# A fourth place for exps, tables moved, and turned rows handled one tile later in the second attention of a four-stage block

## The chip, the cores and the metric

One Trainium2 chip, 8 NeuronCores, the same program on each, one batch element of the input per core. The cores don't talk to each other. The metric is the device time of one execution in microseconds, on the slowest core.

## What is computed

```python
x = x + attn_a(layernorm(x))   # 16 heads, softmax(q k) summed over keys, times v of the query
x = x + ffn(layernorm(x))      # 8 experts, top 2, and a shared expert
x = x + attn_b(layernorm(x))   # this case's stage
x = x + ffn(layernorm(x))

# attn_b, for n = 2048 tokens, 16 query heads, one key/value head of 64
k, v = xn @ Wkv;  a learned null key and value are put in front
sim = q k^T / 8 + bias[head, i - j]        # the bias comes from a small network
sim = where(j > i, -max, sim)              # causal
out = softmax(sim) @ v                     # per head
return layernorm(out @ Wo) * out_ln_g + out_ln_b
```

## The kernel before

The kernel is written in raw instructions with hand-placed semaphores: one program for each engine, in `tensor_prog`, `vector_prog`, `scalar_prog`, `gpsimd_prog` and `sync_prog`. The order on each engine is the order in the code, and `wait_ge` holds an engine until a semaphore has a value. The stages follow each other: first attention, feed-forward, second attention (`tensor_attn_b`, `scalar_attn_b`, `vector_attn_b`, `gpsimd_attn_b`), feed-forward. The change lies in the second attention and in the layer norm at its end.

**The second attention** goes over 32 pairs `g` of two heads: `c = g // 8` is one of four blocks of 512 queries, `p = g % 8` the pair of heads. Since it is causal, a pair has `4 * (c + 1)` tiles of 128 keys: 4, 8, 12 or 16. In the last four of them only queries from `lead(g, t)` = 0, 128, 256, 384 on are computed, so these tiles get narrower. `r` counts tiles over all pairs, `n` counts slots: tiles and, in the first pair of each quarter, one slot for the null key behind tile 0. `TILE0[g]` and `SLOT0[g]` are where a pair begins.

A tile's work goes over three engines:

- TensorE: `scores` (L1280 to L1299) writes 128 x 2 x 512 scores into one of two banks of psA (`sbank(n)`) and waits for exp `n - 2`.
- ScalarE: the exp (L1531) writes them as bf16 into a ring of three places, `ering[:, r % 3]`, and waits for multiplication `r - 3`.
- VectorE: the multiplication (L2049) with the exponential of the bias and the mask, out of a table in `arA` (`ebv`), into a ring of four places, `pring`.
- TensorE: `values` (L1301 to L1321), three slots behind the scores, adds the products with v into a bank of psB (`obank(g)`, two banks, by `g % 2`). Tile 0 of a pair waits for `b_ocp >= g - 1`: the copy out of the same bank, two pairs back.

When a pair is done, VectorE normalises it (`normalize`: a reciprocal, L2019, and a product, L2024) behind the multiplication of tile 2 of the next pair, TensorE turns the rows (`turn`, four transposes, L1328), and VectorE copies them to `optT` (`output`, L2033). The places of these steps are three dictionaries:

```python
    NORM_AT = {TILE0[g_] + 2: g_ - 1 for g_ in range(1, NGEN)}
    COPY_AT = {TILE0[g_] + 4: g_ - 1 for g_ in range(1, NGEN)}
    TURN_AT = {TILE0[g_] + 5: g_ - 1 for g_ in range(1, NGEN)}
```

In TensorE's loop the turn stands behind the scores of its tile and ahead of the values of three slots before. For a pair of four tiles, `TILE0[g] + 4` and `+ 5` are tiles 0 and 1 of the next pair.

**Tables.** The table of a pair is loaded from DRAM (`TBLh`) with a transfer on SyncE's queue (L689) into a region of 8192 elements of `arA` that is used as a ring of 8, 4, 2, 2 places of 1024, 2048, 3072, 4096 elements (`EBRING`, `EBN`, `eb_span`). A transfer waits until the last pair whose table overlaps the new one is multiplied (`eb_last`, on `b_mul`). SyncE takes them in order.

**Shift row.** `out_ln_b` is added to each of the 16 tiles of the residual `stream` by an accumulating transfer on POOL's queue (L905), all issued one behind the other when the attention begins. VectorE waits for all 16 before the projection (`d_outb`).

**The projection** (L1349 on) has 16 tiles of 128 tokens. Per tile: TensorE's product with Wo (16 matmuls, L1354) into one of three banks, ScalarE's two passes for the sum and the sum of squares (L1549, L1554) and the root (`rstd`, L1537, L1540), VectorE's variance (`variance`, L2065 and L2068, for the next tile, two instructions on 128 x 1), scaling with the mean taken off (L2080, which frees the bank), scaling and addition to `stream` (L2087), and then the statistics of the next layer norm (`end_stats`, L587, L588, L591). That layer norm goes on with ScalarE (`end_rstd`, L598, L600, L603), POOL's normalisation (`end_norm`, L609, reads `stream`), TensorE's transposes (`end_transpose`, L617), ScalarE's copy (`end_copy`, L623), and TensorE's gate product (`end_gate`, L630). ScalarE takes `end_rstd` two tiles and `end_copy` four tiles behind its passes; TensorE takes the transposes three and the gates four tiles behind its product.

Of the kernel before, what the change touches and what calls it, by code (L numbers as in the profile page):

```python
# [15 lines left out]
NLT = 16  # L16
# [19 lines left out]
def build_nc():  # L36
# [99 lines left out]
    arC = sbuf("arC", [128, 10240], BF16)  # L136
    arD = sbuf("arD", [128, 6144], BF16)
    xn_tok = sbuf("xn_tok", [128, 2, 1024], BF16)
# [189 lines left out]
    ering = cb(arC, 6144, [3, 2, 512])  # L328
# [97 lines left out]
    NGEN = 32  # L426
# [4 lines left out]
    SLOT0, TILE0 = [0], [0]  # L431
# [16 lines left out]
    COPY_AT = {TILE0[g_] + 4: g_ - 1 for g_ in range(1, NGEN)}  # L448
    TURN_AT = {TILE0[g_] + 5: g_ - 1 for g_ in range(1, NGEN)}
# [28 lines left out]
    EBN = [512, 1024, 1536, 2048]  # L478
    EBRING = [8, 4, 2, 2]

    def eb_span(g):
        c, p = g // 8, g % 8
        o = (p % EBRING[c]) * 2 * EBN[c]
        return o, o + 2 * EBN[c]
# [409 lines left out]
    def gpsimd_attn_b(e):  # L894

        e.wait_ge(sm["b_qev"], 32)
        e.wait_ge(sm["b_vrev"], 4)
        e.wait_ge(sm["b_kev"], 4)
        e.dma_start(wores, WoM.rearrange("a p c -> p a c")
                    ).then_inc(sm["d_wo"], 16)  # L900
        e.dma_start(outg_b, OutLnG.broadcast_to([128, D])
                    ).then_inc(sm["d_outln"], 16)
        for lt in range(NLT):
            e.wait_ge(sm["ln_norm"], 33 + lt)
            e.dma_start(stream[:, lt, :], OutLnB.broadcast_to([128, D]),  # L905
                        accum_op=Alu.add).then_inc(sm["d_outb"], 16)
        for lt in range(NLT):
            end_norm(e, 3, lt, lt)
# [334 lines left out]
    def tensor_attn_b(e):  # L1243
# [103 lines left out]
        for s in range(NLT + 4):  # L1347
# [11 lines left out]
            if s >= 4:  # L1359
                end_gate(e, 3, s - 4, s - 4)  # L1360
            if 3 <= s < NLT + 3:
                end_transpose(e, 3, s - 3, s - 3)
# [131 lines left out]
    def scalar_attn_b(e):  # L1494
# [22 lines left out]
        for g in range(NGEN):  # L1517
            c = g // 8
            for n, t, r in slots(g):
# [7 lines left out]
                else:  # L1527
                    a = lead(g, t)
                    if r >= 3:
                        e.wait_ge(sm["b_mul"], r - 2)  # L1530
                    e.activation(ering[:, r % 3, :, a:512],  # L1531
# [11 lines left out]
        for lt in range(NLT):  # L1543
            if lt >= 4:
                end_copy(e, 3, lt - 4, lt - 4)
# [13 lines left out]
            if lt >= 2:  # L1559
                end_rstd(e, 3, lt - 2, lt - 2)  # L1560
        rstd(NLT - 1)
        for lt in range(NLT - 2, NLT):
            end_copy(e, 3, lt - 2, lt - 2)
            end_rstd(e, 3, lt, lt)
# [418 lines left out]
    def vector_attn_b(e):  # L1983
# [53 lines left out]
        for g in range(NGEN):  # L2037
# [3 lines left out]
            for n, t, r in slots(g):  # L2041
# [5 lines left out]
                if r >= 4:  # L2047
                    e.wait_ge(sm["b_av"], r - 3)
                e.tensor_tensor(pring[:, r % 4, :, a:512],  # L2049
                                ering[:, r % 3, :, a:512],  # L2050
# [186 lines left out]
```

## Time and profile before

| | us |
|---|---|
| median of 3 runs | 1895.87 (1871.99 to 1928.09) |
| the profiled execution | 1844.99 |
| its span, slowest core (core 1) | 1843.4 |
| the other cores' spans | 1794.5 to 1829.4 |
| PE, DVE, ACT, POOL busy in the span | 1508.2, 1186.8, 1093.0, 443.9 |

The profile is of core 1 and of one execution; its instructions have a start and a duration. PE is TensorE, PEld its weight loads, DVE VectorE, ACT ScalarE, SP SyncE. In brackets stands how long an engine was idle ahead of an instruction, and which instruction of which engine and line ended that. A row with x4 is four instructions of one line in a row.

### The profile page before, as it was taken

The page shows a single profiled execution, that of the slowest core. Times are in us where ns is not written, and L with a number is a line of the kernel's source. Part 1 is how long each engine was busy: PE and PEld are TensorE (multiplying, and loading weights), DVE is VectorE, ACT ScalarE, POOL GpSimd, SP SyncE. Part 2 cuts the span into 40 slices and gives each one's busy share as a digit, 9 for nine tenths or more (in the row PEclk, how much of TensorE's full clock was granted, in tenths as well). Part 3 has the DMA queues.
Part 4 walks back from the last instruction along what each step waited for, and adds up shares of the span by engine and source line. Part 5 has one row for each costly group of instructions (what it writes and reads, how often), then busy time and mean ns, then how long its engine had stood idle before and what let it go on. Part 6 is the DMA issues. An engine that isn't in the chain of part 4 may idle for free.

```text
span 1843.4 us, 35407 instructions; the slowest of 8 cores (1794.5 to 1843.4 us)
## 1 busy us (share of the span) xinstructions
PE 1508.2 (82%) x11723; PEld 722.4 (39%) x11723; DVE 1186.8 (64%) x1709; ACT 1093.0 (59%) x1885; POOL 443.9 (24%) x455
## 2 busy tenths in 40 slices
PE   3899998899878987887898897777878869888871
PEld 2322222222212233455563444444444434655620
DVE  5588988988858776433337727776776975333348
ACT  2698998999999824112122657898996752222200
POOL 4200000000000021555544722000000214555442
PEclk9898898998888997988998999999999979898985
DMA  7755424414705921879865629732220125687789
GB/s 205 128 82 69 54 39 69 63 30 63 111 16 145 112 85 59 279 233 312 256 212 183 194 70 193 169 70 82 69 71 7 53 81 198 224 297 241 261 254 330
DMA packets 85726, 261.41 MB, mean 142 GB/s; under 512 B 24078, under 2 KB 28430, under 8 KB 77360
## 3 DMA queue, kind: packets, MB, share of 16 engines
q0 software_dynamic: 49376, 151.94, 36.2%
q1 hardware_dynamic: 33776, 98.81, 16.1%
q10 hardware_dynamic: 2400, 8.40, 1.1%
q8 instruction: 102, 1.67, 0.4%
q14 instruction: 72, 0.59, 0.1%
HBM read 339.59 MB, written 76.62 MB: 226 GB/s over the span
## 4 chain that ended last, share of the span: by engine, by line
PE 34%; ACT 24%; issue 18%; DVE 13%; DMA 6%; POOL 2%; another core or an unknown queue 1%; ACTq 1%; DVEq 0%; SPq 0%; POOLq 0%
ACT arD L1455 8%; ACT arC L1531 7%; PE psB L1157 6%; PE psA L1143 6%; PE psA L1120 3%; ACT arC L1461 3%; ACT xn_tok L1461 3%; PE psA L1223 2%; DMA xnT<-w_b,widx 2%; DMA arA<-ys,arC 2%; DMA arC<-w_b,widx 2%; PE psB L953 1%; PE psA L1039 1%; PE psA L1131 1%; PE psB L1311 1%
## 5 line engine op out<-in xcount | busy, mean ns | idle before, releaser
L1488 ACT ACTIVATE arD<-psA,b1all 128x128 bf16<-128x128 f32 x312 | 89.2, 368 | 348.7 <-PE psA L1143 218.9
L1531 ACT ACTIVATE arC<-psA 128x1024 bf16<-128x1024 f32 (+1 forms) x320 | 262.3, 907 | 31.9 <-PE psA L1297 18.2
L1917 DVE COPY arA<-psB 128x1024 f32<-128x1024 f32 x78 | 95.5, 1225 | 236.5 <-PE psB L1157 199.5
L2049 DVE TENSOR_TENSOR arD<-arC,arA 128x1024 bf16<-128x1024 bf16 (+1 forms) x320 | 189.8, 609 | 79.0 <-ACT arC L1531 69.0
L953 PE MATMUL psB<-xnT,arC 128*128 128x512 bf16 x768 | 220.2, 395 | 3.9 <-DVE xnT L580 2.9
L1455 ACT ACTIVATE arD<-psA 128x1024 bf16<-128x1024 f32 x171 | 182.1, 1065 | 14.0 <-PE psA L1043 13.0
L1742 DVE TENSOR_REDUCE Sa<-xn_tok 128x1 f32<-128x1024 f32 x128 | 155.4, 1214 | 41.7 <-ACT xn_tok L1461 39.8
L1742 DVE TENSOR_REDUCE Sa<-arC 128x1 f32<-128x1024 f32 x128 | 155.5, 1215 | 30.9 <-ACT arC L1461 28.1
L1297 PE MATMUL psA<-arA,arC 64*128 64x512 bf16 (+3 forms) x640 | 116.4, 355 | 46.4 <-ACT arC L1531 41.9
L1039 PE MATMUL psA<-arA 64*128 64x512 bf16 x342 | 140.4, 414 | 14.6 <-ACT arD L1455 6.1
L609 POOL TENSOR_SCALAR arA<-stream,Sa 128x1024 bf16<-128x1024 f32 x24 | 28.6, 1193 | 432.7 <-ACT Sa L603 432.7
L1143 PE MATMUL psA<-arA,xnT 128*128 128x128 bf16 x1664 | 111.2, 224 | 26.0 <-issue 17.6
L1311 PE MATMUL psB<-arC,arD 128*128 128x65 bf16 x2176 | 122.8, 196 | 7.5 <-DVE arD L2049 4.7
L1043 PE MATMUL psA<-arB 64*128 64x512 bf16 x299 | 122.6, 414 | 0.0
L1157 PE MATMUL psB<-xnT,arD 128*128 128x512 bf16 x416 | 110.0, 408 | 11.7 <-issue 9.6
L1143 PEld LDWEIGHTS psA<-arA,xnT 128*128 128x128 bf16 x1664 | 100.5, 101 | 31.6 <-issue 30.5
L1311 PEld LDWEIGHTS psB<-arC,arD 128*128 128x128 bf16 x2176 | 86.1, 98 | 65.7 <-issue 60.3
L1455 ACT ACTIVATE arD<-psB 128x1024 bf16<-128x1024 f32 x85 | 90.4, 1064 | 6.5 <-PE psB L1043 5.7
L953 PEld LDWEIGHTS psB<-xnT,arC 128*128 128x128 bf16 x768 | 55.3, 99 | 99.0 <-issue 72.4
L1461 ACT ACTIVATE arC<-psA 128x1024 f32<-128x1024 f32 x85 | 90.8, 1069 | 5.0 <-PE psA L1043 4.2
L1461 ACT ACTIVATE xn_tok<-psA 128x1024 f32<-128x1024 f32 x86 | 91.3, 1061 | 2.9 <-PE psA L1043 2.5
L837 POOL DMA_INDIRECT arA<-xn,arC x78 | 83.0, 1064 | 32.3 <-issue 25.5
(360 smaller groups left out, 2875.3 us busy)
## 6 DMA issues: line engine op xcount, KB each, us to landing
ys<-arA SPq DMA_DIRECT2D x78, 512.0 KB
stream<-x SPq DMA_DIRECT2D x32, 512.0 KB, 12.7
w_b<-W_t POOLq DMA_DIRECT2D x16, 1024.0 KB, 18.5
stream<-out_ln_b POOLq DMA_DIRECT2D x16, 512.0 KB, 48.5
arA<-tbl SPq DMA_DIRECT2D x8, 1024.0 KB, 5.8
out<-stream ACTq DMA_DIRECT2D x16, 512.0 KB
arC<-w_inT_t POOLq DMA_DIRECT2D x24, 256.0 KB, 4.7
xn<-arA SPq DMA_DIRECT2D x24, 256.0 KB, 2.3
```

Source lines behind the costliest of these rows:

```text
L953: mm = e.matmul(ps, wring[:, j % 6, kk, :], xnT[:, kk, ts(lsub, 512)], start=(kk == 0), stop=(kk == 7))
L1039: e.matmul(abank(2 * v + h)[:, 0:512], qkb[own, p % 2, 0, ts(qt)], qkb[own, p % 2, 1, ts(2 * half, 512)], start=True, stop=True)
L1043: e.matmul(abank(2 * v + h)[:, 512:1024], qswap(p)[other, ts(qt)], kswap(p)[other, ts(half, 512)], start=True, stop=True).then_inc(sm["a_q ...
L1143: mm = e.matmul(psA[:, (j % 2) * 512 + m * 128: (j % 2) * 512 + m * 128 + 128], w1r[j % 3][:, o:o + 128], xT[:, j % 2, k, :], start=(k == ...
L1157: mm = e.matmul(psB[:, (j % 2) * 1024 + dc * 512: (j % 2) * 1024 + dc * 512 + 512], hd[:, j % 2, hc, :], w2r[j % 3][:, o:o + 512], start=( ...
L1297: mm = e.matmul(sbank(n)[:, h, a:512], kT[64 * h:64 * h + 64, ts(t)], qT[64 * h:64 * h + 64, p, c * 512 + a:c * 512 + 512], start=True, st ...
L1311: mm = e.matmul(obank(g)[:, i, 65 * h:65 * h + 65], pring[:, r % 4, h, ts(i)], vA[:, t, 0:65], start=(t == 0 and h == 0 and i % 2 == 0), s ...
L1455: e.activation(escr, abank(u), AF.Exp, bias=-CSTAB, scale=0.125, accum_out=Sa[:, p % 2, col:col + 1]).then_inc(sm["a_exp"], 1)
L1461: e.activation(esum[v % 2], abank(u), AF.Exp, bias=-CSTAB, scale=0.125).then_inc(sm["a_exp"], 1)
L1531: e.activation(ering[:, r % 3, :, a:512], sbank(n)[:, :, a:512], AF.Exp, bias=-CSTAB, scale=0.125).then_inc(sm["b_exp"], 1)
L1742: e.tensor_reduce(Sa[:, p % 2, col:col + 1], esum[v % 2], axis=AX, op=Alu.add).then_inc(sm["a_red"], 1)
L2049: e.tensor_tensor(pring[:, r % 4, :, a:512], ering[:, r % 3, :, a:512], ebv(g, x0, 512 - a), Alu.mult).then_inc(sm["b_mul"], 1)
```

## The change

- The fourth place for exps is the second half of `xn_tok`, which is free in this stage. The exp waits for multiplication `r - 4` in place of `r - 3`.
- Turn and copy of a pair's rows stand one tile later, at tiles 6 and 5 of the next pair.
- With 12 tiles a pair, odd pairs' tables lie at 5120 in place of 3072.
- Each of the 16 transfers of the shift row waits for the end of a pair, pair 11 for the first to pair 26 for the last.
- In the projection ScalarE takes `end_rstd` three and `end_copy` five tiles behind its passes, TensorE transposes four and gates five tiles behind its product, with one step more at the end.

```diff
--- before.py
+++ after.py
@@ -325,7 +325,8 @@
     outg_b = cb(arC, 0, [1024])
     kT = cb(arC, 2048, [2048])
     vA = cb(arC, 4096, [16, 128])
-    ering = cb(arC, 6144, [3, 2, 512])
+    eslot = [cb(arC, 6144 + 1024 * i, [2, 512]) for i in range(3)] + [
+        xn_tok[:, 1, :].rearrange("p (h x) -> p h x", h=2)]
     vtmp = cb(arC, 9216, [4, 64])
     nkz = cb(arC, 9472, [8, 16])
     flip = cb(arC, 9856, [128])
@@ -445,8 +446,8 @@
 
     SLOTS = [(g_, t, r) for g_ in range(NGEN) for n, t, r in slots(g_)]
     NORM_AT = {TILE0[g_] + 2: g_ - 1 for g_ in range(1, NGEN)}
-    COPY_AT = {TILE0[g_] + 4: g_ - 1 for g_ in range(1, NGEN)}
-    TURN_AT = {TILE0[g_] + 5: g_ - 1 for g_ in range(1, NGEN)}
+    COPY_AT = {TILE0[g_] + 5: g_ - 1 for g_ in range(1, NGEN)}
+    TURN_AT = {TILE0[g_] + 6: g_ - 1 for g_ in range(1, NGEN)}
 
     KV_AT = {7: (0, 0), 9: (0, 2), 12: (1, 0), 14: (1, 2)}
 
@@ -480,7 +481,7 @@
 
     def eb_span(g):
         c, p = g // 8, g % 8
-        o = (p % EBRING[c]) * 2 * EBN[c]
+        o = (p % EBRING[c]) * (5120 if c == 2 else 2 * EBN[c])
         return o, o + 2 * EBN[c]
 
     def eb_last(g):
@@ -902,6 +903,7 @@
                     ).then_inc(sm["d_outln"], 16)
         for lt in range(NLT):
             e.wait_ge(sm["ln_norm"], 33 + lt)
+            e.wait_ge(sm["b_mul"], TILE0[12 + lt])
             e.dma_start(stream[:, lt, :], OutLnB.broadcast_to([128, D]),
                         accum_op=Alu.add).then_inc(sm["d_outb"], 16)
         for lt in range(NLT):
@@ -1344,7 +1346,7 @@
 
         e.wait_ge(sm["d_wo"], 16)
         e.wait_ge(sm["b_exp"], SLOT0[NGEN])
-        for s in range(NLT + 4):
+        for s in range(NLT + 5):
             if s < NLT:
                 e.wait_ge(sm["b_ocp"], (24, 24, NGEN - 1, NGEN)[min(s, 3)])
                 if s >= 3:
@@ -1356,10 +1358,10 @@
                                       wores[:, i, ts(dc, 512)],
                                       start=(i == 0), stop=(i == 7))
                 mm.then_inc(sm["b_oproj"], 1)
-            if s >= 4:
-                end_gate(e, 3, s - 4, s - 4)
-            if 3 <= s < NLT + 3:
-                end_transpose(e, 3, s - 3, s - 3)
+            if s >= 5:
+                end_gate(e, 3, s - 5, s - 5)
+            if 4 <= s < NLT + 4:
+                end_transpose(e, 3, s - 4, s - 4)
 
 
     def scalar_prog(e):
@@ -1526,9 +1528,9 @@
                                  ).then_inc(sm["b_exp"], 1)
                 else:
                     a = lead(g, t)
-                    if r >= 3:
-                        e.wait_ge(sm["b_mul"], r - 2)
-                    e.activation(ering[:, r % 3, :, a:512],
+                    if r >= 4:
+                        e.wait_ge(sm["b_mul"], r - 3)
+                    e.activation(eslot[r % 4][:, :, a:512],
                                  sbank(n)[:, :, a:512], AF.Exp, bias=-CSTAB,
                                  scale=0.125).then_inc(sm["b_exp"], 1)
 
@@ -1541,8 +1543,8 @@
                          scale=-0.5).then_inc(sm["b_rstd"], 1)
 
         for lt in range(NLT):
-            if lt >= 4:
-                end_copy(e, 3, lt - 4, lt - 4)
+            if lt >= 5:
+                end_copy(e, 3, lt - 5, lt - 5)
             e.wait_ge(sm["b_oproj"], lt + 1)
             if lt > 0:
                 e.wait_ge(sm["b_sumsq"], 2 * lt - 1)
@@ -1556,12 +1558,12 @@
                          ).then_inc(sm["b_sumsq"], 1)
             if lt > 0:
                 rstd(lt - 1)
-            if lt >= 2:
-                end_rstd(e, 3, lt - 2, lt - 2)
+            if lt >= 3:
+                end_rstd(e, 3, lt - 3, lt - 3)
         rstd(NLT - 1)
-        for lt in range(NLT - 2, NLT):
-            end_copy(e, 3, lt - 2, lt - 2)
-            end_rstd(e, 3, lt, lt)
+        for lt in range(NLT, NLT + 3):
+            end_copy(e, 3, lt - 5, lt - 5)
+            end_rstd(e, 3, lt - 3, lt - 3)
         for lt in range(NLT - 2, NLT):
             end_copy(e, 3, lt, lt)
 
@@ -2047,7 +2049,7 @@
                 if r >= 4:
                     e.wait_ge(sm["b_av"], r - 3)
                 e.tensor_tensor(pring[:, r % 4, :, a:512],
-                                ering[:, r % 3, :, a:512],
+                                eslot[r % 4][:, :, a:512],
                                 ebv(g, x0, 512 - a), Alu.mult
                                 ).then_inc(sm["b_mul"], 1)
                 if r in NORM_AT:
```

## Rows read from the trace of the kernel before

**Rows 1.** Busy us of each engine in a stretch (x instructions), PEclk, DMA, GB/s

```profile
1294.00:1404.00 110.00, 87.43 (x1201) 51.44 (x1198) 83.78 (x144) 104.32 (x122) 0.00 (x0) 0.99 0.19 59
1415.00:1486.00 71.00, 59.34 (x409) 29.52 (x408) 64.05 (x92) 50.96 (x132) 14.32 (x12) 1.00 0.12 45
```

The engines stand in the order PE, PEld, DVE, ACT, POOL.

**Rows 2.** Waits of 1103 to 1404 us: total, times, longest

```profile
ACT arC L1531 <- PE psA L1297: 18.2, 21, 5.1
...
ACT arC L1531 <- DVE arD L2049: 12.3, 37, 0.7
```

**Rows 3.** Timeline at the start of pair 24: start, duration, instruction, idle before

```profile
1287.95 1.90 DVE L2049 TENSOR_TENSOR arD<-arC,arA 128x1024 bf16<-128x1024 bf16 x3 [7.12 <-DMA arA<-tbl]
...
1290.52 2.96 ACT L1531 ACTIVATE arC<-psA 128x1024 bf16<-128x1024 f32 x3 [5.15 <-PE psA L1297]
1293.98 8.31 ACT L1531 ACTIVATE arC<-psA 128x1024 bf16<-128x1024 f32 x10 [0.51 <-PE psA L1297]
```

**Rows 4.** Landing: all tables (L689), shift row (L905), the two tables at 1281 us

```profile
DMA to landing us min/median/max: 4.1/5.8/14.1
...
DMA to landing us min/median/max: 26.7/48.5/66.8
...
arA<-tbl SPq DMA_DIRECT2D x2, 1024.0 KB, 7.5
```

**Rows 5.** Timeline of two pairs of 12 tiles, then one of 8 tiles

```profile
1220.73 0.38 PE L1328 MATMUL psB<-identb,arD 128*128 128x128 bf16 x4 [0.54 <-DVE arD L2024]
...
1221.84 4.47 ACT L1531 ACTIVATE arC<-psA 128x1024 bf16<-128x1024 f32 x6 [0.35 <-DVE arD L2049]
...
1232.55 4.47 ACT L1531 ACTIVATE arC<-psA 128x1024 bf16<-128x1024 f32 x6 [0.35 <-DVE arD L2049]
...
1170.02 0.90 ACT L1531 ACTIVATE arC<-psA 128x512 bf16<-128x512 f32 x2 [0.46 <-PE psA L1297]
```

**Rows 6.** Timeline of a pair of 4 tiles

```profile
1127.42 0.69 DVE L2049 TENSOR_TENSOR arD<-arC,arA 128x1024 bf16<-128x1024 bf16 x1 [0.44 <-ACT arC L1531]
...
1128.03 0.42 DVE L2033 COPY xnT<-psB 128x512 bf16<-128x512 bf16 x1
...
1128.37 0.88 DVE L2049 TENSOR_TENSOR arD<-arC,arA 128x768 bf16<-128x768 bf16 x2
...
1128.70 0.40 PE L1311 MATMUL psB<-arC,arD 128*128 128x65 bf16 x8 [0.37 <-DVE xnT L2033]
...
1129.81 2.64 ACT L1531 ACTIVATE arC<-psA 128x1024 bf16<-128x1024 f32 x4 [0.94 <-PE psA L1297]
```

**Rows 7.** Timeline of a tile of the projection, and L2065 over the kernel

```profile
1448.01 0.21 DVE L591 BATCH_NORM_AGGREGATE lnmv<-bnst 128x2 f32<-128x12 f32 x1
...
1448.31 0.30 ACT L598 ACTIVATE Sa<-lnmv,epsb 128x1 f32<-128x1 f32 x1 [1.34 <-DVE lnmv L591]
...
1449.07 1.19 POOL L609 TENSOR_SCALAR arA<-stream,Sa 128x1024 bf16<-128x1024 f32 x1 [4.14 <-ACT Sa L603]
1449.31 0.96 DVE L2065 TENSOR_TENSOR lnb<-lnb 128x1 f32<-128x1 f32 x1
1449.71 1.02 ACT L1549 ACTIVATE arA<-psB 128x1024 f32<-128x1024 f32 x1
...
1451.13 3.62 PE L1354 MATMUL psA<-arB,xnT 128*128 128x512 bf16 x16
...
1452.10 0.20 ACT L1540 ACTIVATE lnb<-lnb 128x1 f32<-128x1 f32 x1
...
1453.34 0.21 DVE L591 BATCH_NORM_AGGREGATE lnmv<-bnst 128x2 f32<-128x12 f32 x1
...
L2065 DVE TENSOR_TENSOR lnb<-lnb x16: 151/962/991, 1414.5 to 1492.3; 128x1 f32<-128x1 f32 x16
```

The last row gives the shortest, median and longest duration in ns.

**Rows 8.** Timeline at the end of the first attention, POOL and VectorE

```profile
704.81 1.19 POOL L609 TENSOR_SCALAR xn_tok<-stream,Sa 128x1024 bf16<-128x1024 f32 x1 [2.43 <-ACT Sa L603]
...
705.24 0.69 DVE L587 BATCH_NORM_STATS2 bnst<-stream 128x6 f32<-128x512 f32 x1
```

## The prediction

> **What bounds the kernel now.** The diff touches the second attention (1103 to 1404 us) and the output projection behind it (1405 to 1506 us), so I read first the busy table by stretch there. In a stretch of the long pairs ScalarE is busy 104.32 of 110 us and VectorE 83.78: the exps are the bound. In the projection VectorE is busy 64.05 of 71 us, ScalarE 50.96 [rows 1]. Then the list of waits for the attention: ScalarE's exps waited 18.2 us for the scores and 12.3 us for a free place, some 30 us in all [rows 2]. The timeline then showed four places where these and VectorE's losses arise; each is a part below. The 32 pairs come in four groups of 8, c = 0 to 3, with 4, 8, 12, 16 tiles a pair; t is a tile's number in its pair.
>
> **Tables.** The first pair of c = 3 (pair 24) multiplies with a table that overlaps that of pair 23, so its 1 MB transfer was released only when pair 23 was done. VectorE sat 7.12 us for it, and ScalarE 5.15 us, then 0.51 us more while TensorE ran slowly behind the pause [rows 3]. With pair 17, 19, 21, 23 moved up by 2048 elements, pair 24's table overlaps only pair 22's. It is released one pair earlier, and has the length of pair 23 to land: pairs of 12 tiles follow each other at 1232.55 - 1221.84 = 10.7 us [rows 5], 10.3 once a stop is gone (below). Two such tables together landed in a median of 7.5 us [rows 4], so nothing is left to wait for: minus 5.15 + 0.51 = 5.7 us. What is given up: pair 17's table now waits for pair 15 and not 14, and still has a whole pair. No other pair waited for a table in the trace, and it is not late anywhere else. Bounds: 0 (a new wait of the same size) to minus 7.1.
>
> **Shift row.** Its 16 accumulating transfers ran together at the start, and the last landed 66.8 us after its issue [rows 4]: about 75 us from first issue to last landing, so 4.7 us each. Now one starts at each of 16 pair ends. They are read only after the attention, and the last is released at the end of pair 26, some 70 us before that. POOL's queue has nothing else behind them until the projection. Value 0; where it could cost is rival 4.
>
> **Fourth place and later turn, c = 2 and 3.** In each long pair ScalarE stops twice. The first stop, 0.35 us at 1221.84, is named a wait for the multiplication, but TensorE is as late: it waited 0.54 us for the normalised rows before the turn at 1220.73, then did turn, values and the scores of tile 6, which were done only just before that exp [rows 5]. So neither edit alone would remove it. With the turn behind the scores of tile 6 these scores wait only for exp 4 and are done before exp 5 ends; with four places exp 6 needs only multiplication 2; the turn finds its rows ready. Back-to-back exps overlap by 0.10 us, so the stop costs 0.45. Fifteen such stops (one is inside the table's pause): minus 6.6 us (14.7 stops' worth, as some are shorter). The second stop (0.29 us, before a pair's tile 0) comes from the three narrow tiles, where an exp is shorter than TensorE's work for a slot and only two banks hold scores; it stays. Bounds: 0 to minus 7.5.
>
> **c = 1.** Here tile 6 is already narrow. The stop of 0.46 us before it [rows 5] goes, but the turn, some 0.2 us of TensorE, moves in among the narrow tiles, where TensorE is last, and values 3 now wait for a multiplication. By hand from the same pair's times tile 0 of the next pair starts 0.2 us earlier: 7 pairs, minus 1.4 us (0 to minus 3).
>
> **c = 0: here the change costs.** A pair of four tiles takes 2.64 + 0.94 = 3.58 us, and the chain is: exp 0, its multiplication (1127.42, 0.69), the copy of the turned rows of two pairs back (1128.03, 0.42), which frees the bank for values 0 (1128.70), behind which the next pair's first scores are queued [rows 6]. The copy is put one tile later on VectorE: multiplication 1 comes ahead of it, and that must wait for exp 1. Exp 1 (768 wide, about 0.80) ends 0.7 us after exp 0; adding 0.18 for the semaphore, multiplication 1 starts 0.1 us later than the copy did, and takes half of the pair of 0.88, say 0.48. So the copy, values, scores and next exp come 0.57 us later in every pair: 6 pairs, plus 3.4 us. Pair 8 pays more: the slot of the null key lies between its tiles 0 and 1, so the copy waits for an exp that comes two slots on, and scores 3 are queued behind values 0. From exp 1's start, by the same rows: 1.02 + 0.18, 0.61 to the copy (1127.42 to 1128.03), 0.67 to the values, 1.11 to the next exp = 3.6 us to exp 3, where 1.9 (two exps back to back) was enough: plus 1.7 us. Together plus 5.1 (0 to plus 7). The fourth place can't hide it, since the scores themselves are late.
>
> **Projection.** One tile takes 1453.34 - 1448.01 = 5.33 us on VectorE, without idle time [rows 7]. It starts with a loop: the statistics of a tile (1448.01) release ScalarE's root at 1448.31, which had waited 1.34 us for them; this releases POOL's normalisation at 1449.07 (1.19 us); and VectorE's tiny product at 1449.31 takes 0.96 us, until POOL has ended. Alone it takes 0.151, the shortest of the line, whose median is 962 ns [rows 7]. So VectorE loses 0.8 us a tile, and since the loop is locked to its own statistics, it hits each time. VectorE's own work is 5.33 - 0.80 = 4.53 us.
>
> The Trainium skill (SBUF — State Buffer, section Who interferes with whom) has the rule: a VectorE instruction with two SBUF inputs and a GpSimd instruction that reads SBUF share a port, and whoever starts second is blocked whole; one with a single SBUF input doesn't contend. The trace agrees in this row.
>
> The change lets ScalarE take the root one tile later, when the statistics are long there. POOL's start is then set by ScalarE's order: its first pass over a tile starts at 1449.71, the last piece ahead of the roots at 1452.10, so with the root's 0.76 us to POOL the normalisation starts 2.39 + 0.1 + 0.76 = 3.3 us after that pass [rows 7], and that some 0.15 us after the tile's product (3.62 us on TensorE), which in turn starts when VectorE has freed its bank with L2080. Count from that moment: 0.2 + 3.6 + 0.15 + 3.3 = 7.25, less one period 4.53 = 2.7 to 3.9 us into VectorE's tile. There lie the second half of the statistics (1.8 to 3.4) and L2080 (from 3.4, one input in PSUM). Statistics run untouched beside POOL: 0.69 us, as ever, in the middle of POOL's 1.19 at 704.81 [rows 8]. So the lost 0.8 us go. By the busy table, 71 us are 13.3 tiles, so TensorE needs 59.34 / 13.3 = 4.46 us a tile and ScalarE 3.83 [rows 1], both under 4.53. From tile 2 to 15: 13 x 0.8 = 10.4, plus 0.7 for the pair before, minus 11.1 us (bounds: plus 5, by rival 1 at its worst, to minus 12). At the end ScalarE has three copies and roots in another order, and one more step of transposes and gates; most runs beside VectorE's last tiles. I allow plus 0.5, between 0 and one more normalisation, 1.19 us.
>
> **Sum.** -5.7 - 6.6 - 1.4 + 5.1 - 11.1 + 0.5 = -19.2 us. The profiled execution took 1844.99 us (span 1843.4) and would take 1825.8. The median of the runs shown is 1895.87 us, 51 us above it, and they lie between 1871.99 and 1928.09. Nothing touched is in a stage whose length the clock would scale, so I take the same 19 us off: 1876.7, and say 1877.
>
> **Rivals.**
> 1. *POOL hits another instruction.* If ScalarE or TensorE lags by over 0.6 us, the normalisation reaches the tiny product again, or holds up L2087 (two SBUF inputs, 1.28 us). The Trainium skill's same section speaks for it: the one that starts second is blocked whole. TensorE's and ScalarE's small margins speak for it, the fixed distances above against it. VectorE's period then stays at 5.33 in most tiles: -19.2 + 11.1 = -8, 1888 us (at worst 4.53 + 1.19 = 5.72 us a tile, 1893). Chance 0.25.
> 2. *The first stop stays* in c = 2 and 3, because the scores, with only two banks, are ready 0.05 to 0.1 us before they are needed and the turn's slot uses that up: -19.2 + 6.6 = -12.6, 1883 us. Chance 0.12.
> 3. *c = 0 costs little*, if TensorE's order absorbs the later copy: 1871 us. Chance 0.08.
> 4. *Slower.* Transfers of the shift row and tables now start at the same pair ends, from pair 12 on. The slowest table landed 14.1 us after its issue [rows 4], beside the 16. A pair of c = 2 gives it 10.3 us. If one shift row transfer is enough to bring the tables there, VectorE waits 3.8 us in each of 7 pairs: +27 us, 1903 us. It decides when table plus shift row take over 10.3 us; 4.7 us and a table alone come to about that only if they don't overlap, and two tables of 1 MB did in 7.5. Chance 0.06. Changes of c = 0 alone can't outweigh the rest.
>
> The forecast has 0.49. The cases' own range is 1868 to 1890; as the runs before spread by -24 and +32 us about their median and a new median can fall to either side, the range is 1848 to 1901. A measurement of this kernel tells about 2% (38 us) from no change; only that spread takes 19 us there: faster 0.14, same 0.81, slower 0.05.
>
> **What would show it.** In the profile after: no wait for a table at pair 24; pairs of 12 and 16 tiles at 10.3 and 13.9 us with one stop each; c = 0 pairs at 4.1 us; L2065 at 0.16 us in the projection and tiles at 4.5 us. I am wrong if L2065, L2068 or L2087 are still long, if VectorE waits for tables, or if c = 0 costs more than 7 us.

## The result, and the profile after

| | before | after |
|---|---|---|
| median of all runs, us | 1862.01 (1841.95 to 1928.09, 10 runs) | 1824.03 (1817.48 to 1916.58, 10 runs) |
| the profiled execution | 1844.99 | 1826.83 |
| its span, slowest core | 1843.4 (core 1) | 1825.3 (core 1) |

The ratio is 0.9864 [0.9839, 0.9889]: 1.4% faster, which is within the 2% that the prediction calls no change. Some executions of either kernel take some per cent longer than its others, and the ratio leaves out those that lie over 1.5% above its fastest: among them the three runs of before that were shown first (1871.99 to 1928.09), while five of the seven others lie between 1841.95 and 1852.03. The forecast of 1877 stood on the median of those three, so the time measured, 1824, lies below its whole range (1848 to 1901). The same sum on the profiled execution gave 1825.8, and that one took 1826.83.

The sum came out, but not all of its parts did. The stages, from the first exp of one group of pairs to the first of the next, and the projection from its first product to the last gate, on the slowest core of each profile:

| us | c = 0 | c = 1 | c = 2 | c = 3 | attention | projection |
|---|---|---|---|---|---|---|
| before | 29.78 | 59.31 | 88.07 | 122.37 | 299.53 | 100.4 |
| after | 35.51 | 62.51 | 85.35 | 113.32 | 296.69 | 87.6 |
| difference | +5.7 | +3.2 | -2.7 | -9.05 | -2.8 | -12.8 |
| predicted | +3.4 | +0.3 | -3.2 | -9.1 | -8.6 | -10.6 |

In the row of the prediction its 6.6 us for the stops of the long pairs are divided over c = 2 (3.2) and c = 3 (3.4), and pair 8 counts in c = 1.

The rest is in stages that the diff doesn't touch: the first exp comes 6.5 us earlier (1097.13 against 1103.61), and the part behind the projection is 4 us longer. In ten profiles taken later (that of the longest execution left out) the first exp lies anywhere between 1091.3 and 1104.5, and the part behind the projection varies by 10 us, so these two are scatter. The projection has some too: in the five later profiles of kernels that leave it untouched it takes 97.6 to 99.2 us, so 100.4 is the longest of six, and in the four others with the new order 85.9 to 87.7. That 18.2 us were measured where 19.2 were summed is in part luck: attention fell short by 5.8 us, the projection gave 2.2 more, and the scatter 2.5.

**Pairs of four tiles** (compare [rows 6]). First ScalarE's exps in the timeline of after:

```profile
1104.65 2.21 ACT L1533 ACTIVATE arC<-psA 128x1024 bf16<-128x1024 f32 x3 [0.52 <-PE psA L1299]
...
1108.80 2.31 ACT L1533 ACTIVATE arC<-psA 128x1024 bf16<-128x1024 f32 x3 [1.51 <-PE psA L1299]
...
1113.57 2.32 ACT L1533 ACTIVATE arC<-psA 128x1024 bf16<-128x1024 f32 x3 [1.80 <-PE psA L1299]
```

then all engines of after over one such pair:

```profile
1119.53 1.26 DVE L2051 TENSOR_TENSOR arD<-arC,arA 128x1024 bf16<-128x1024 bf16 x2 [1.66 <-PE psB L1313]
...
1120.71 0.42 DVE L2035 COPY xnT<-psB 128x512 bf16<-128x512 bf16 x1
...
1121.38 0.59 PE L1313 MATMUL psB<-arC,arD 128*128 128x65 bf16 x8 [0.60 <-DVE xnT L2035]
...
1122.34 0.61 PE L1299 MATMUL psA<-arA,arC 64*128 64x512 bf16 x2
...
1123.11 1.02 ACT L1533 ACTIVATE arC<-psA 128x1024 bf16<-128x1024 f32 x1 [1.79 <-PE psA L1299]
```

and TensorE in stretches of after (PE, PEld, DVE, ACT, POOL, then PEclk, DMA, GB/s):

```profile
1107.00:1110.00 3.00, 1.77 (x28) 1.15 (x28) 1.79 (x7) 1.49 (x3) 0.00 (x0) 0.98 0.98 132
...
1110.00:1120.00 10.00, 8.57 (x76) 5.02 (x77) 6.31 (x15) 5.86 (x9) 0.00 (x0) 0.50 0.85 150
```

The chain is the one predicted: two multiplications in a row, then the copy (1120.71), the values that waited for it, the scores, the exp. The first pair that runs so takes 1108.80 - 1104.65 = 4.15 us, which is 3.58 + 0.57 to the hundredth. But the next ones take 4.77. Between them the granted clock goes from 1.00 to 0.50, the lower of its two levels: the scores of a full tile take 0.61 us and not 0.39. Ahead of the fall TensorE was busy 1.77 of 3 us. In before the clock fell as well, once, behind a stretch with 1.87 of 3 us, but it came back in the next pair:

```profile
1118.00:1121.00 3.00, 1.87 (x24) 1.11 (x22) 2.14 (x5) 2.40 (x4) 0.97 (x2) 1.00 1.05 160
1121.00:1124.00 3.00, 2.97 (x30) 1.90 (x30) 1.75 (x6) 1.55 (x3) 0.00 (x0) 0.53 1.04 138
...
1127.00:1130.00 3.00, 2.41 (x36) 1.60 (x35) 2.41 (x6) 2.02 (x5) 0.00 (x0) 1.00 1.03 238
```

So what the changed order does is that it doesn't come back: on each of the eight cores of after the clock is at 0.50 for 20 us or more without a break (core 1: from 1109.87 to 1137.18), in before on six cores for under 7 us and on two not at all. The busy table hides this: at half speed PE looks busier (8.57 of 10) with fewer matmuls (76 against 108 in before, same stretch).

**Pair 8**, TensorE in the timeline of after:

```profile
1132.86 3.58 PE L1293 MATMUL psA<-arA,arC 128*16 128x512 bf16 x8
...
1139.94 0.40 PE L1313 MATMUL psB<-arC,arD 128*128 128x65 bf16 x8 [1.81 <-DVE xnT L2035]
```

The scores of the null key take 3.58 us (1.89 in before), and values 0 wait 1.81 us for the copy. From its first exp to that of pair 9 it takes 1146.23 - 1132.64 = 13.59 us, 4.7 more than before (8.88), where 1.7 was predicted.

**Long pairs and pair 24** (compare [rows 3, 5]), ScalarE and VectorE in the timeline of after:

```profile
1259.86 2.86 ACT L1533 ACTIVATE arC<-psA 128x1024 bf16<-128x1024 f32 x3 [0.29 <-DVE arD L2051]
...
1270.12 2.85 ACT L1533 ACTIVATE arC<-psA 128x1024 bf16<-128x1024 f32 x3 [0.29 <-DVE arD L2051]
...
1282.05 0.69 DVE L2051 TENSOR_TENSOR arD<-arC,arA 128x1024 bf16<-128x1024 bf16 x1 [1.49 <-ACT arC L1533]
...
1282.61 0.68 ACT L1526 ACTIVATE xn_tok<-psA,tb 16x512 bf16<-16x512 f32 x1 [1.09 <-PE psA L1293]
1283.20 1.91 ACT L1533 ACTIVATE arC<-psA 128x1024 bf16<-128x1024 f32 x2
```

The first stop is gone, the second stays, and a pair of 12 tiles takes 10.26 us. Pair 24 starts with no wait for a table.

**Projection** (compare [rows 7]), one tile in the timeline of after, and L2067 (L2065 of before) over the kernel:

```profile
1433.54 1.19 POOL L610 TENSOR_SCALAR arA<-stream,Sa 128x1024 bf16<-128x1024 f32 x1 [3.89 <-ACT Sa L604]
1433.63 0.21 DVE L592 BATCH_NORM_AGGREGATE lnmv<-bnst 128x2 f32<-128x12 f32 x1
1433.76 1.26 DVE L2082 SCALAR_TENSOR_TENSOR arD<-psA,lnb,arC 128x1024 f32<-128x1024 f32 x1
...
1434.93 0.15 DVE L2067 TENSOR_TENSOR lnb<-lnb 128x1 f32<-128x1 f32 x1
...
1438.15 0.21 DVE L592 BATCH_NORM_AGGREGATE lnmv<-bnst 128x2 f32<-128x12 f32 x1
...
L2067 DVE TENSOR_TENSOR lnb<-lnb x16: 149/150/159, 1404.0 to 1471.4; 128x1 f32<-128x1 f32 x16
```

The tile takes 1438.15 - 1433.63 = 4.52 us (4.53 predicted). POOL's normalisation now ends at 1434.73, and the tiny product starts 0.2 us behind it and takes 0.15 us. That is later than predicted (4.4 us into the tile where 2.7 to 3.9 was worked out) and has little room.

**Landings**, all tables and the shift row, after (compare [rows 4]):

```profile
DMA to landing us min/median/max: 3.7/7.1/12.3
...
DMA to landing us min/median/max: 5.2/9.4/11.8
```

The shift row's transfers land in a median of 9.4 us where it was 48.5, and the slowest table in 12.3 where it was 14.1.

### The profile page after: what moved, and what is told of

Same layout as the page of the kernel before. It is cut to its first block, busy times and chain, and to the rows that moved or that the text cites. A ratio compares the mean times of both kernels' runs of the same rounds, so it can differ in the third digit from the quotient of the medians.

```text
span 1825.3 us, 35422 instructions; the slowest of 8 cores (1783.0 to 1825.3 us)
## 1 busy us (share of the span) xinstructions
PE 1509.4 (83%) x11723; PEld 720.8 (39%) x11723; DVE 1173.1 (64%) x1709; ACT 1090.9 (60%) x1885; POOL 443.3 (24%) x455
## 4 chain that ended last, share of the span: by engine, by line
PE 33%; ACT 25%; issue 18%; DVE 11%; DMA 6%; POOL 3%; another core or an unknown queue 2%; ACTq 1%; DVEq 0%; SPq 0%; POOLq 0%
ACT arD L1457 8%; ACT arC L1533 7%; PE psB L1159 5%; PE psA L1145 4%; PE psA L1122 3%; ACT arC L1463 3%; ACT xn_tok L1463 3%; DMA xnT<-w_b,widx 3%; PE psA L1225 2%; PE psB L955 2%; DMA arA<-ys,arC 2%; PE psA L1041 1%; ACT xn_tok L1533 1%; PE psA L1299 1%
## 5 line engine op out<-in xcount | busy, mean ns | idle before, releaser
L1533 ACT ACTIVATE arC<-psA 128x1024 bf16<-128x1024 f32 (+2 forms) x240 | 211.9, 972 | 20.6 <-PE psA L1299 17.0
L2051 DVE TENSOR_TENSOR arD<-arC,arA 128x1024 bf16<-128x1024 bf16 (+2 forms) x240 | 149.8, 637 | 70.3 <-ACT arC L1533 61.3
L1159 PE MATMUL psB<-xnT,arD 128*128 128x512 bf16 x416 | 104.6, 393 | 12.6 <-issue 7.3
L1041 PEld LDWEIGHTS psA<-arA 64*128 64x128 bf16 x342 | 31.6, 94 | 150.3 <-issue 149.6
```

Of the source, the lines that this page charges most:

```text
L1041: e.matmul(abank(2 * v + h)[:, 0:512], qkb[own, p % 2, 0, ts(qt)], qkb[own, p % 2, 1, ts(2 * half, 512)], start=True, stop=True)
L1159: mm = e.matmul(psB[:, (j % 2) * 1024 + dc * 512: (j % 2) * 1024 + dc * 512 + 512], hd[:, j % 2, hc, :], w2r[j % 3][:, o:o + 512], start=( ...
L1533: e.activation(eslot[r % 4][:, :, a:512], sbank(n)[:, :, a:512], AF.Exp, bias=-CSTAB, scale=0.125).then_inc(sm["b_exp"], 1)
L2051: e.tensor_tensor(pring[:, r % 4, :, a:512], eslot[r % 4][:, :, a:512], ebv(g, x0, 512 - a), Alu.mult).then_inc(sm["b_mul"], 1)
```

## The experiments

Each row of stages below is that of the slowest core of one profiled execution, in the order c = 0, 1, 2, 3.

**Tables alone**, on the kernel before:

```diff
-        o = (p % EBRING[c]) * 2 * EBN[c]
+        o = (p % EBRING[c]) * (5120 if c == 2 else 2 * EBN[c])
```

> The kernel before with the tables of the odd pairs of 12 tiles moved, and nothing else. Theory: pair 24's wait of VectorE for its table (7.1 us) is gone, the 122.4 us from the first exp of pair 24 to the end of the last one (before) become 116.7, about what eight pairs at 14.4 us and the null slot take; pairs of 4, 8 and 12 tiles stay at 3.58, 7.13 and 10.72 us. Rival (part of the gain in the last group came from ring and turn clearing the pause): 119 us or more stay, or pair 17 now waits for its table.

Measured: 29.68, 61.66, 87.84, 116.86; profiled at 1833.0. Pair 24's wait is gone, in the timeline of this kernel:

```profile
1280.88 0.68 ACT L1524 ACTIVATE xn_tok<-psA,tb 16x512 bf16<-16x512 f32 x1 [1.08 <-PE psA L1291]
1281.47 4.66 ACT L1531 ACTIVATE arC<-psA 128x1024 bf16<-128x1024 f32 x5
```

c = 3 is 5.5 us shorter, as the term said (5.7). But the wait list of another core (core 3), VectorE from 1050 to 1300 us, has waits that the slowest core of before did not have:

```profile
DVE arD L2049 <- DMA arA<-tbl: 12.0, 4, 4.2
```

On six of the eight cores VectorE waited 1 to 4 times, 3.1 to 13.4 us in all, each in the pairs of 8 tiles or at the start of the first pair of 12. They are what the shift row is about (below).

**Projection alone**, on the kernel before (ScalarE's two steps one tile later in the same way):

```diff
-            if s >= 4:
-                end_gate(e, 3, s - 4, s - 4)
-            if 3 <= s < NLT + 3:
-                end_transpose(e, 3, s - 3, s - 3)
+            if s >= 5:
+                end_gate(e, 3, s - 5, s - 5)
+            if 4 <= s < NLT + 4:
+                end_transpose(e, 3, s - 4, s - 4)
```

> The kernel before with only the order in the projection changed (roots three and copies five tiles behind, transposes four, gates five). Theory: L2065 falls from a median of 0.96 to 0.15 us, a tile from 5.33 to 4.53 us, and from the first product to the last gate 100.2 us become 87 to 88: the whole run is 0.6 to 0.7% faster (ratio 0.993 to 0.994). Rival (the projection gained from the attention ahead of it, or from the shift row's transfers being elsewhere): a tile stays above 5 us.

Measured: the projection takes 86.8 us (100.4 before, 87.6 after), L2065 a median of 149 ns; the four runs took 1824.38, 1824.96, 1863.9 and 1887.61. So this edit alone gives some 12 us (11 to 14 against the six projections of the old order), the greater part of the change's gain, and it needs none of the others.

**Fourth place and later turn**, on the kernel before, without tables and shift row:

```diff
-    COPY_AT = {TILE0[g_] + 4: g_ - 1 for g_ in range(1, NGEN)}
-    TURN_AT = {TILE0[g_] + 5: g_ - 1 for g_ in range(1, NGEN)}
+    COPY_AT = {TILE0[g_] + 5: g_ - 1 for g_ in range(1, NGEN)}
+    TURN_AT = {TILE0[g_] + 6: g_ - 1 for g_ in range(1, NGEN)}
...
+                    if r >= 4:
+                        e.wait_ge(sm["b_mul"], r - 3)
+                    e.activation(eslot[r % 4][:, :, a:512],
```

> The kernel before with the fourth place and the later turn and copy, tables, shift row and projection as before. Theory: pairs of 12 and 16 tiles at 10.27 and 13.9 us, of 8 tiles at 6.93; pairs of 4 tiles at 4.77 us as in the changed kernel, 35.5 us for the first eight pairs and some 13.6 for pair 8; net about 5 us lost in the attention up to pair 15 and some 9 lost or gained in all with the rest: from first to last exp about 302 us against 299.5 before. Rival (the shift row's transfers having left the first pairs is what lets TensorE's granted clock fall there): pairs of 4 tiles at 4.15 us.

Measured: 35.54, 66.39, 84.34, 119.83; profiled at 1834.56. Pairs of four tiles take 4.77 us here too, so neither tables nor shift row make them slow. c = 1 holds a wait of 3.4 us for a table.

**The change with the old places in the first eight pairs**:

```diff
-    COPY_AT = {TILE0[g_] + 5: g_ - 1 for g_ in range(1, NGEN)}
+    COPY_AT = {TILE0[g_] + (4 if g_ < 8 else 5): g_ - 1
+               for g_ in range(1, NGEN)}
-    TURN_AT = {TILE0[g_] + 6: g_ - 1 for g_ in range(1, NGEN)}
+    TURN_AT = {TILE0[g_] + (5 if g_ < 8 else 6): g_ - 1
+               for g_ in range(1, NGEN)}
```

> The changed kernel with turn and copy at the old tiles (5 and 4) for what pairs 1 to 7 turn, and one tile later from pair 8 on. Theory: the copy of a pair's rows behind the second multiplication is the whole loss of the first nine pairs, clock included. Pairs of 4 tiles return to 3.58 us and pair 8 to about 8.9 us: 10 us less than the changed kernel, ratio to the kernel before about 0.981. Rival (TensorE's low granted clock there has another reason, such as the missing transfers or the fourth place): pairs of 4 tiles stay above 4.1 us, and the ratio near 0.985.

Measured: 29.01, 57.52, 84.52, 113.31, attention 284.36; 1810.17 us median (1803.48 to 1813.01, 6 runs), ratio to before 0.9822 [0.9781, 0.9863]. In the timeline of this kernel a pair takes 1103.01 - 1099.43 = 3.58 us again:

```profile
1099.43 2.21 ACT L1535 ACTIVATE arC<-psA 128x1024 bf16<-128x1024 f32 x3 [0.52 <-PE psA L1301]
...
1101.23 0.42 DVE L2037 COPY xnT<-psB 128x512 bf16<-128x512 bf16 x1
...
1103.01 1.73 ACT L1535 ACTIVATE arC<-psA 128x1024 bf16<-128x1024 f32 x2 [0.94 <-PE psA L1301]
```

Its attention is the shortest of all versions run, 12.3 us shorter than the change's: the later place costs 6.5 us in c = 0 and 5.0 in c = 1 (pair 8) and is worth its gain only from pair 9 on. (The two ratios come from separate measurements against before, and their intervals overlap; the stage times tell the two kernels apart.)

**Is it the clock?** The change, with the scores of tiles 1 to 3 of each pair of four tiles computed twice into the same bank, so that TensorE rests less while the order stays:

```diff
-                for h in range(2):
+                for h in (0, 1) * (2 if c == 0 and t > 0 else 1):
```

> The changed kernel in which TensorE does the scores of tiles 1, 2 and 3 of each pair of 4 tiles twice (same bank, same result), so that it is busier there. Theory: those pairs take 4.77 us because TensorE, idle while it waits for the late copy, is granted its lower clock (scores of 128x512 at 0.61 us and not 0.39). With more work in the waiting time the clock stays up and a pair takes 4.15 to 4.3 us, the prediction's chain without the clock. Rival (the low clock has another reason, or the extra 0.57 us and the rest are all chain): 4.77 us or more.

Measured: 32.54, 59.0, 84.28, 113.47; one run, 1810.06. In the timeline and the stretches of this kernel:

```profile
1109.90 2.31 ACT L1533 ACTIVATE arC<-psA 128x1024 bf16<-128x1024 f32 x3 [1.44 <-PE psA L1299]
...
1114.05 1.73 ACT L1533 ACTIVATE arC<-psA 128x1024 bf16<-128x1024 f32 x2 [1.44 <-PE psA L1299]
```

```profile
1110.00:1120.00 10.00, 7.12 (x103) 4.10 (x102) 6.50 (x16) 7.09 (x11) 0.00 (x0) 1.00 0.82 171
```

TensorE does more work and the pair is shorter: 4.15 us at a granted clock of 1.00. That splits the cost: 0.57 us of chain, which stays, and 0.62 us of clock, which the extra matmuls buy back. Pair 8, whose own scores are not doubled, splits in the same way, as the clock is at 1.00 there too:

```profile
1126.50 1.02 ACT L1533 ACTIVATE arC<-psA 128x1024 bf16<-128x1024 f32 x1 [1.44 <-PE psA L1299]
...
1136.67 2.86 ACT L1533 ACTIVATE arC<-psA 128x1024 bf16<-128x1024 f32 x3 [0.29 <-PE psA L1299]
```

It takes 10.17 us here, 8.88 in before and 13.59 in the change: 1.3 us of chain, where the prediction had 1.7, and 3.4 of clock.

**Does an earlier copy help?** The change with copy and turn of the first eight pairs at tiles 3 and 4, a tile earlier than before; taken twice:

```diff
+    COPY_AT = {TILE0[g_] + (3 if g_ < 8 else 5): g_ - 1
+    TURN_AT = {TILE0[g_] + (4 if g_ < 8 else 6): g_ - 1
```

> The changed kernel with turn and copy even earlier for what pairs 1 to 7 turn, at tiles 4 and 3. Theory: values 0 then waits only for its own multiplication, and a pair of 4 tiles takes 3.2 to 3.4 us (VectorE's own work is about 3.35) against 3.58 with the old tiles: 1 to 3 us less than with the old tiles, ratio to the kernel before 0.980 to 0.981. Rival (the turn, now nearer to the normalisation, holds TensorE in front of the next scores): 3.6 us or more, no gain or a loss against the old tiles.

> The changed kernel with copy and turn of the first eight pairs' rows at tiles 3 and 4 (two earlier than the change, one earlier than before), seen a second time because the first look fell into a disturbed execution. Theory (in pairs of 4 tiles the copy's place alone decides, and at + 4 the pair is at the bound of its exps and their order): 4-tile pairs at 3.4 to 3.6 us, c = 0 at 28 to 29.5 us, granted clock 1.00 there. Rival (an earlier copy only moves VectorE's work and the pair waits at the turn, so TensorE rests and its clock falls): pairs at 3.8 us or more, c = 0 over 32 us, granted clock under 0.9.

Measured: the first, 6 runs from 1811.68 to 1914.21 us, ratio 0.9851 [0.9757, 0.9946]; the second, one run, 1817.03, stages 35.22, 58.99, 84.28, 114.23. Timeline and stretches of the second:

```profile
1117.18 0.58 PE L1332 MATMUL psB<-identb,arD 128*128 128x128 bf16 x4 [0.25 <-DVE arD L2028]
...
1117.87 0.42 DVE L2037 COPY xnT<-psB 128x512 bf16<-128x512 bf16 x1 [0.64 <-PE psB L1332]
...
1121.62 1.02 ACT L1535 ACTIVATE arC<-psA 128x1024 bf16<-128x1024 f32 x1 [1.15 <-PE psA L1301]
```

```profile
1120.00:1130.00 10.00, 9.05 (x86) 5.53 (x84) 6.82 (x18) 5.79 (x9) 0.00 (x0) 0.50 0.46 135
```

My theory fell, and the rival holds: the pair takes 4.53 us (1117.09 to 1121.62) at 0.50. The copy is early, but the turn now waits for the normalised rows and VectorE for the turn. The place of before is the best of the three: a tile earlier costs about as much as a tile later. How much of the 4.53 us is chain and how much is clock was not separated here.

**Fourth place alone, and later turn alone**, each on the kernel before (the edit is its half of the diff of the third experiment):

> The kernel before with the fourth place for exps alone. Theory of the prediction (neither edit alone removes the first stop of a long pair, because the scores of tile 6 are late behind the turn, whatever the ring has room for): the first stop stays at 0.3 to 0.4 us, now named a wait for TensorE's scores, and pairs of 12 tiles stay at 10.6 to 10.75 us; c = 2 takes 87.5 to 88.2 us as before. Pairs of 4 tiles stay at 3.58 us. Rival (the ring was the whole cause, as the wait was named before): the stop goes, pairs at 10.3 us, c = 2 at 84.5 us.

> The kernel before with turn and copy one tile later alone. Theory of the prediction: the exp of tile 6 still has to wait for multiplication 3 with three places, so a stop of about 0.2 to 0.35 us stays, named a wait for VectorE; pairs of 12 tiles at 10.5 to 10.7 us, c = 2 near 87 us. Rival (the late turn was the whole cause): the stop goes, pairs at 10.3 us, c = 2 at 84.5 us. Pairs of 4 tiles, where the fourth place should play no part: 4.1 to 4.8 us as in the changed kernel, c = 0 33 to 35.5 us; if they stay at 3.58, the fourth place is what slows them.

Measured with the fourth place alone: 29.02, 65.67, 87.82, 123.57 (VectorE waited 13.6 us for tables, 3 times), one run, 1837.11. Its exps:

```profile
1207.88 1.02 ACT L1532 ACTIVATE arC<-psA 128x1024 bf16<-128x1024 f32 x1 [0.35 <-DVE arD L2050]
...
1218.59 1.02 ACT L1532 ACTIVATE arC<-psA 128x1024 bf16<-128x1024 f32 x1 [0.35 <-DVE arD L2050]
```

In the long pairs nothing changed: the stop of 0.35 us is there and the pair takes 10.71 us. The row still names VectorE, though with four places that exp needs a multiplication long done; as expected it is the scores that are late, only the name did not move. In the next pair of this kernel they end 0.16 us ahead of the exp:

```profile
1228.76 0.39 PE L1298 MATMUL psA<-arA,arC 64*128 64x512 bf16 x2
...
1229.31 1.02 ACT L1532 ACTIVATE arC<-psA 128x1024 bf16<-128x1024 f32 x1 [0.35 <-DVE arD L2050]
```

It did change one short pair: pair 3, which takes 3.86 us in before, takes 3.59 here.

With the later turn alone: 36.32, 62.61, 84.68, 119.43; one run, 1838.87. Its exps:

```profile
1206.10 9.18 ACT L1531 ACTIVATE arC<-psA 128x1024 bf16<-128x1024 f32 x11
1215.57 9.97 ACT L1531 ACTIVATE arC<-psA 128x1024 bf16<-128x1024 f32 x12 [0.29 <-DVE arD L2049]
1225.83 4.69 ACT L1531 ACTIVATE arC<-psA 128x1024 bf16<-128x1024 f32 x5 [0.29 <-DVE arD L2049]
...
1297.88 4.05 ACT L1531 ACTIVATE arC<-psA 128x1024 bf16<-128x1024 f32 x4 [5.20 <-PE psA L1297]
```

Here the rival was right: with three places twelve exps run without a stop, 10.26 us a pair, just as in the change. And it alone makes the four-tile pairs slow (c = 0 at 36.32). The last row is pair 24's wait, which stays without the tables' edit. Why three places are enough shows at tile 3 of a pair, first in before, then in this kernel:

```profile
1231.22 1.28 DVE L2049 TENSOR_TENSOR arD<-arC,arA 128x1024 bf16<-128x1024 bf16 x2
...
1232.01 0.39 PE L1297 MATMUL psA<-arA,arC 64*128 64x512 bf16 x2
```

```profile
1240.71 1.88 DVE L2049 TENSOR_TENSOR arD<-arC,arA 128x1024 bf16<-128x1024 bf16 x3
...
1240.93 0.39 PE L1297 MATMUL psA<-arA,arC 64*128 64x512 bf16 x2 [0.17 <-ACT arC L1531]
```

Multiplication 3 starts 4.62 us behind the pair's first exp in both (at 1231.22 and 1240.71) and takes 0.69 us; the turn never stood in its way. What moved are the scores of tile 6: they start 0.79 us behind it in before and 0.22 here. Exp 6 starts 0.14 us behind the end of multiplication 3, so three places are just enough. The whole effect in the long pairs is the turn's. The fourth place is worth 0.28 us in pair 3 (4.77 us in the third experiment, 5.05 here), and nothing else in these stages shows it.

**The port, by another form of instruction**: before, with the tiny product and the subtraction behind it as TENSOR_SCALAR, which read one full operand and one scalar a partition:

```diff
-            e.tensor_tensor(o[:, 3:4], o[:, 0:1], o[:, 0:1], Alu.mult
+            e.tensor_scalar(o[:, 3:4], o[:, 0:1], o[:, 0:1], None,
+                            op0=Alu.mult).then_inc(sm["b_var"], 1)
...
+            e.tensor_scalar(o[:, 2:3], o[:, 1:2], 1.0 / 1024.0, o[:, 3:4],
```

> The kernel before in which the two tiny instructions of the variance (L2065, L2068) have one tensor input in SBUF and take the other number as a scalar operand. Theory (a port shared with POOL): L2065 takes 0.15 us in the middle of POOL's normalisation, and now L2087, with two SBUF inputs, runs into the rest of it: 1.7 to 1.8 us and not 1.28, a tile 5.0 us and not 5.33. Rival (L2065 waited for something else, such as ScalarE's sums): it stays at 0.96 us and the tile at 5.33.

Measured: one run, 1837.04; the tile takes 4.82 us (1437.82, 1442.65, 1447.47) where before took 5.33. L2065 over this kernel:

```profile
L2065 DVE TENSOR_SCALAR lnb<-lnb x16: 202/203/213, 1411.5 to 1482.6; 128x1 f32<-128x1 f32 x16
```

It is never stretched, though it still runs in the middle of POOL's normalisation (1439.13, beside POOL from 1438.89 for 1.19 us). What runs later was: L2087, with two tensor operands, took a median of 1542 ns (1285 in before). So the product of 0.96 us was waiting for POOL, and whether an instruction waits there hangs on its operands. The Trainium skill (SBUF — State Buffer, section Who interferes with whom) says that a VectorE instruction with two SBUF inputs contends with a GpSimd instruction that reads SBUF, and that one with at most one such input, outside the modes that use both ports, doesn't. This trace agrees: the two forms on the same data take a median of 962 and 203 ns.

**Shift row alone**, on the kernel before:

```diff
             e.wait_ge(sm["ln_norm"], 33 + lt)
+            e.wait_ge(sm["b_mul"], TILE0[12 + lt])
```

> The kernel before with only the shift row's transfers moved. Theory: beside the 16 transfers the tables of the pairs of 8 tiles land late, which VectorE waits for on some cores (in the profiled execution of before cores 6 and 7 waited 11 and 12 us beside the pause at pair 24, core 1 nothing). Moved, no core waits there, tables of 512 KB land in 4 to 6 us and not 11.7 to 19, and the run is 0.1 to 0.5% faster; pairs of 4 tiles stay at 3.58 us and pair 24 still waits 7 us. Rival (the transfers are hidden anyway, as the prediction had it): ratio 1.000.

Measured: 29.87, 59.29, 87.84, 126.9; 1847.06 us median over 4 runs, ratio 1.0014 [0.9875, 1.0152], which doesn't tell it from nothing. But on every core VectorE waited for a table exactly once, at pair 24 (6.9 to 10.5 us). In before that is so on cores 0 to 5 only; cores 6 and 7 waited 4 and 5 times. First before, then this kernel, VectorE's waits on core 7 from 1050 to 1300 us:

```profile
DVE arD L2049 <- DMA arA<-tbl: 19.4, 5, 7.1
```

```profile
DVE arD L2050 <- DMA arA<-tbl: 10.5, 1, 10.5
```

Tables of 512 KB landed in a median of 4.9 us on core 1 and on core 7, where in before it was 11.7 and 19.6. So the 16 accumulating transfers did hold up tables, on some cores and not on the one that I had read. Over all profiles, from pair 8 to the start of pair 16: with the shift row at its old place 21 of 56 cores waited for a table (none of the eight with the later turn alone, two to six in the others), with it moved none of 48. In the five profiles of the change or variants of it no core waited for a table at all.

## Why the prediction was wrong, and where it was right

- **The step that failed is the last one, the anchor.** The sum was made on the profiled execution (1844.99 to 1825.8) and then taken off the median of the three runs shown, which gave 1877. Those three were spread over 3% and lay 27 to 83 us above the profiled execution, and the range of 1848 to 1901 was drawn about them. Seven more runs brought the median of before down to 1862.01, with five of them between 1841.95 and 1852.03; the changed kernel took 1824.03 in the median and 1826.83 profiled.
- **c = 0 was mis-sized by the clock.** The chain was right in place and size (0.57 us, seen in the pair at 1104.65 and again with doubled scores). Left out was that TensorE, with more idle time in each pair, is granted 0.50: another 0.62 us. Measured 5.7 us for 3.4. So the sentence that nothing touched lies in a stage whose length the clock would scale was wrong. With pair 8 the loss is 10.4 us where 5.1 was summed and 7 was the bound: of the prediction's signs of being wrong, "c = 0 costs more than 7 us" came true.
- **Pair 8** cost 4.7 us for 1.7: 1.3 us is the chain, seen alone at the full clock, and 3.4 the low clock, half of it in the null key's scores (3.58 for 1.89 us).
- **Fourth place and turn in c = 2 and 3.** The sum held (c = 2 -2.7 for -3.2, c = 3 -9.05 for -9.1 with the tables), the reason half. "Neither edit alone would remove it" was true of the fourth place (10.71 us) and false of the turn (10.26 us). With three places exp 6 needs multiplication 3, and that ends at the same point of the pair in before and with the later turn, 0.14 us ahead of where exp 6 can start. c = 1 without pair 8 gave -1.5 for -1.4.
- **Tables:** -5.5 for -5.7, by themselves.
- **Shift row:** costed at 0 from core 1 alone. For that core it was right (c = 1 takes 59.31 us in before and 59.29 with the row moved); on cores 6 and 7 of the same trace, tables cost 18.2 and 19.4 us of VectorE's waiting, 11 and 12 of them beside the wait at pair 24. It can decide which core is last. That this is why the ratio (0.9864 of some 1845 is 25 us) is more than the sum of 19 is argued, not shown. Rival 4, that the edit itself makes tables late, is false: no such wait on any core.
- **Projection:** -12.8 for -10.6, about 1 us of it scatter: the six projections of the old order lie at 98.8 in the mean, the five of the new one at 86.8. The tile was right (4.52 for 4.53); POOL came 0.5 us later than worked out and still clear of the product.
- The chances (0.81 for within 2%) fit the ratio. Rival 1 didn't come (L2089, the L2087 of before, takes 1283 to 1286 ns in all 16 tiles), nor did rival 2 (10.26 us a pair); rival 3, that c = 0 costs little, is false.

## What to carry to other kernels

Check the anchor before the sum: when the runs shown spread by per cents and the profiled execution lies below all of them, the terms belong on the profiled one. A step in a software pipeline that is counted in tiles has a different distance in a short group than in a long one, so place it for each group; here one line (the old place while `g_ < 8`) was worth 12 us. And read the waits of every core, as what is hidden on one can be late on the next.

## What the runs showed of the hardware

- Here added waits on TensorE cost twice. With PE busy 1.77 of 3 us, and no idle stretch in it longer than 0.94 us, the granted clock went from 1.00 to 0.50 and stayed there for the rest of c = 0; 0.57 us of added waiting became 1.19. In before the clock fell behind 1.87 of 3 us and came back. Redundant matmuls in the idle time took back 0.62. The Trainium skill (TensorE: Matmul & The Clock Gate, section A second HAM failure mode: psum-queue depth-cycling) tells of a clock that swings between its two levels because TensorE rests briefly and often between groups of matmuls. The trace of the changed kernel agrees that only short rests came before the fall (the longest 0.94 us); a swing back within c = 0 shows on core 1 in before, and not there.
- A low clock hides in the busy share: 8.57 of 10 us at 0.50 is less work (76 instructions) than 7.12 at 1.00 (103).
- Accumulating transfers of one queue lengthen the landing of tables on another: a median of 11.7 us (core 1) and 19.6 us (core 7) beside them, 4.9 on both without, and unevenly over the cores.
- The same product of 128 x 1 takes 0.15 us alone, 0.96 beside POOL's normalisation with two tensor operands, and 0.20 as TENSOR_SCALAR beside it.
